# Bias rows and first big loads issued after the first gather has landed

**Profiler page.** One profiled execution on the slowest core, in us unless ns is written; L12 is line 12 of the kernel. 1 busy time (PEld: TensorE's weight loads), 2 busy tenths in 40 slices (PEclk: granted clock), 3 DMA queues, 4 the chain that ended last, 5 costly groups with the idle time before them and its releaser, 6 DMA issues.

```text
span 915.7 us, 18920 instructions
## 1 busy us (share of the span) xinstructions
PE 858.8 (94%) x4964; PEld 662.9 (72%) x4964; DVE 656.2 (72%) x1971; ACT 533.4 (58%) x1724; POOL 225.8 (25%) x401
## 2 busy tenths in 40 slices
PE   4368999999999999999999999999999999999998
PEld 2245778777777878777787877778787777778666
DVE  2457977869686876868687786968678696867654
ACT  1486665666565666656566665756656665656521
POOL 2120232314112231312223231312323141122111
PEclk9558999999999999999999999999999999999999
DMA  5535031220403122030403113040312204031000
GB/s 183 149 118 134 3 71 44 48 67 8 95 12 81 33 51 62 21 82 12 101 12 69 44 31 83 3 99 12 70 43 48 66 8 95 12 81 33 14 12 23
DMA packets 31274, 51.05 MB, mean 56 GB/s; under 512 B 8696, under 2 KB 16888, under 8 KB 31252
## 3 DMA queue, kind: packets, MB, share of 16 engines
q1 hardware_dynamic: 30164, 49.48, 20.8%
q0 software_dynamic: 1088, 1.31, 0.9%
HBM read 9.60 MB, written 8.39 MB: 20 GB/s over the span
## 4 chain that ended last, share of the span: by engine, by line
PE 52%; DVE 15%; issue 14%; ACT 9%; POOL 6%; DMA 2%; DVEq 1%; ACTq 0%; POOLq 0%; SPq 0%
PE ps_acc L1310 11%; PE ps_vec L1235 9%; PE ps_vec L1269 7%; PE ps_s L1170 4%; PE ps_turn L1212 4%; PE ps_acc L1281 3%; POOL shared_a L489 3%; DVE ps_s L835 2%; PE ps_t L1189 2%; ACT ps_s L587 2%; DVE shared_a L885 2%; ACT ps_s L585 2%; POOL e_tok L433 2%; PE ps_o L1249 2%; DVE ps_s L838 2%
## 5 line engine op out<-in xcount | busy, mean ns | idle before, releaser
L854 DVE TENSOR_TENSOR ps_t<-ps_t,mask_t 128x256 f32<-128x256 f32 (+1 forms) x192 | 100.4, 523 | 116.1 <-PE ps_t L1189 78.8
L610 ACT ACTIVATE work<-ps_t 128x512 f32<-128x512 f32 x192 | 115.0, 599 | 100.5 <-DVE ps_t L854 100.5
L585 ACT ACTIVATE ps_s<-ps_s,row_min 128x128 f32<-128x128 f32 x256 | 87.8, 343 | 103.0 <-DVE row_min L838 101.2
L1170 PE MATMUL ps_s<-k_stack,q_stack 96*128 96x256 f32 x512 | 110.4, 306 | 18.4 <-ACT ps_s L587 14.7
L1170 PEld LDWEIGHTS ps_s<-k_stack,q_stack 96*128 96x128 f32 x512 | 90.7, 197 | 43.3 <-ACT ps_s L587 20.9
L838 DVE CUSTOM_DVE_ANT_0 ps_s<-ps_s,mask 128x256 f32<-128x256 f32 x256 | 119.0, 465 | 0.0
L587 ACT ACTIVATE ps_s<-ps_s,row_min 128x256 f32<-128x256 f32 x256 | 114.1, 446 | 0.0
L1269 PE MATMUL ps_vec<-at_h,xt_h 128*128 128x512 f32 x256 | 104.5, 408 | 2.0 <-issue 1.0
L1310 PE MATMUL ps_acc<-bt_h,ut_h 128*128 128x512 f32 x256 | 105.2, 411 | 0.0
L1269 PE MATMUL ps_vec<-at_h,xt_l 128*128 128x512 f32 x256 | 100.8, 394 | 0.0
L1310 PE MATMUL ps_acc<-bt_h,ut_l 128*128 128x512 f32 x256 | 100.6, 393 | 0.0
(11 more groups left out here) (161 smaller groups left out, 2003.9 us busy)
## 6 DMA issues: line engine op xcount, KB each, us to landing
q_stack<-q_h SPq DMA_DIRECT2D x128, 128.0 KB, 2.3
q_stack<-q_l SPq DMA_DIRECT2D x64, 128.0 KB, 2.3
out<-shared_a SPq DMA_DIRECT2D x32, 256.0 KB, 2.1
k_stack<-k_h SPq DMA_DIRECT2D x128, 32.0 KB, 1.8
shared_a<-a_t SPq DMA_DIRECT2D x2, 1024.0 KB, 7.9
k_stack<-k_l SPq DMA_DIRECT2D x64, 32.0 KB, 1.8
shared_a<-b_t SPq DMA_DIRECT2D x2, 1024.0 KB, 5.6
work<-w_q SPq DMA_DIRECT2D x4, 256.0 KB, 3.6
```

Of the source, the lines that this page charges most:

```text
L585: nc.scalar.activation(ps_s[:, h % 2, 0:P], ps_s[:, h % 2, 0:P], ACT.Exp, scale=-1.0, bias=row_min[:, c, g, 0:1], accum_out=row_sum[:, c, ...
L610: nc.scalar.activation(dst.rearrange("p g q -> p (g q)"), ps_t[:, :], ACT.Exp, scale=-1.0).then_inc(prob_ready, 1)
L854: nc.vector.tensor_tensor(tiles, tiles, mask_t[:, :].unsqueeze(1).broadcast_to([P, 2 if j < 2 else GROUP, P]), ALU.add).then_inc(masked, 1)
L1170: mm = nc.tensor.matmul(ps_s[:, h % 2, t * S:(t + 1) * S], q_stack[0:STACK, c, g, t, :], k_stack[0:STACK, c, :], start=True, stop=True)
```

**Timings so far.**

- time, median of 3 runs: 915.48 us (914.87 to 916.01)
- the profiled execution: its own time, its span: 917.48 us, 915.7 us
- busy TensorE, VectorE, ScalarE, GpSimd: 94%, 72%, 58%, 25% of the span
- granted TensorE clock, mean: 0.972
- w_q: 4 loads of 256 KB, median from issue to landing: 3.6 us
- w_k, w_v: 256 KB each, issued at 3.78 and 4.25 us: 5.0 and 5.4 us
- bias rows: 256 KB, issued at 4.80 us: 6.8 us
- w_o: 1 MB, issued at 5.35 us: 9.3 us
- first piece of a_t: 1 MB, issued at 7.14 us: median of two a_t pieces 7.9 us
- ScalarE's high part of w_o (L651): starts at 32.34 us
- first scores on TensorE (L1170): start at 35.46 us

**Reference program.**

```python
h = (emb[x] @ W + b) * sqrt(512)                  # emb 12500 x 75, W 75 x 512
n = layernorm(h)
h = h + attention(n @ Wq, n @ Wk, n @ Wv) @ Wo     # causal window of 256, alibi, softmax
n = layernorm(h)
vecs = einsum('arh,bsh->bsar', A, n)               # 64 arrows of rank 16
routes = one_hot(top_k(norm(vecs), 4)).sum / 4
delta = einsum('bsa,ajr,bsr->bsj', routes, B, einsum('bsa,bsar->bsr', routes, vecs))
h = h + n @ W_ffn.T + bias + delta
```

**Patch.** Before SyncE issues the bias rows, it waits until both halves of block 0's gather have landed (TT is 2, each indirect DMA adds 16 to `gathered`). As SyncE works in order, the first pieces of w_o and a_t, which stand behind the bias rows, are issued after that too.

```diff
             sp.dma_start(w_key, w_k.rearrange("(c p) n -> p c n", p=P)).then_inc(kv_in, 16)
             sp.dma_start(w_value, w_v.rearrange("(c p) n -> p c n", p=P)).then_inc(kv_in, 16)
+
+            sp.wait_ge(gathered, 16 * TT)
             sp.dma_start(bias_rows[:, :], bias.rearrange("(o n) -> o n", o=1).broadcast_to([P, D])).then_inc(bias_in, 16)
 
             def load_piece(i):
```

**Estimate beforehand.** The prediction took TensorE (94% busy) to bound the main loop, with the change acting in the serial start before it: 915.5 us less 4.2 us from the earlier gather, delayed loads costing nothing, gives 911.3 us, range 909.0 to 914.0.

**Effect.** Change in run time: -0.3%.

The changed kernel takes 912.79 us (median of 9 executions, 911.78 to 914.24) against 915.48 us before: a ratio of 0.997, 95% interval 0.996 to 0.998, or 2.7 us less. Timed again in the last experiment it took 912.48 us against 916.09 us, a ratio of 0.9967, 0.9955 to 0.9979, or 3.6 us less. The traced execution is the fastest of its nine (span 910.0 us, own time 911.78 us), and the trace before is of an execution 2 us above its median; so that pair of traces, 5.7 us apart, overstates the change. Each kernel was traced a second time (e4 and e6).

The account below looks back on a forecast made before the run.

Parts of the forecast that it names:

- The excess over an undisturbed gather: Block 0's gather in the serial start: queueing behind loads delays its use by 5.4 us, from about 7.9 to 13.36 us.
- The term that was mis-sized: Serial start: remaining weights through near 8.5 us, embeddings doubled at 9.2 us instead of 13.36, a gain of 4.2 us.
- the chain moves as a whole and the loop keeps the gain: From doubling through products, stacking and first scores into the TensorE-bound loop: the 4.2 us gain reaches the end.
- the late loads cost nothing: Delayed 2.25 MB, issued near 9.5 us: in by about 18 us, before ScalarE's first use of w_o near 28 us.
- The rival: TensorE's set-up all at the slow pace: some 3.3 us come back, 914.6 us; no chance of its own given.

Follow-up runs that it names:

- e4: The kernel before, no edit, traced a second time: span 913.6 us, one execution, 915.42 us.
- e6: The changed kernel, no edit, traced and timed again beside the kernel before: 912.48 us, ratio 0.9967 (0.9955 to 0.9979).

**Why the forecast direction held and its size was too large.**

The main cause of the measured 2.7 us (3.6 us when timed again) is the earlier landing of the first block's gather. The bias rows, w_o and a_t, 2.25 MB together, no longer share the DMA engines with it, so GpSimd doubles the embeddings at 10.16 us instead of 13.36 (9.99 instead of 13.10 in a second pair of traces), and the serial set-up behind it starts that much sooner. Other orders of the loads show it step by step: with only a_t held back the doubling starts at 11.96 us, with w_o and a_t at 10.80, with the bias rows too, which is the change, at 10.16 and 9.99, and with every large load held at 7.77. The other half, that the end hangs on that start, is shown by the changed kernel with its doubling held until w_o had landed: 8.0 us later at the doubling, 8.6 us later at the end.

Point by point:

- The excess over an undisturbed gather was put at 5.4 us, from the next block's gather, which is used 2.90 us after its issue. Right: alone, the first gather landed 2.70 us after its issue, and the doubling at 7.77 us is 5.6 us ahead of 13.36.
- The term that was mis-sized is how much of this the change gives back. The forecast had the query, key and value weights, which stay in front, through by 8.5 us, from 1.5 MB at the 338 and 302 GB/s of the stretch between 4 and 8 us, and the doubling behind them at 9.2 us: 4.2 us gained. In the changed kernel the last of them, w_v, landed at about 10.0 us, the gather at 10.10 and the doubling started at 10.16. That the gather comes in behind the weights was right; the weights' time was not. The sum left out that the loads ramp up (168 GB/s between 2 and 4 us in the changed kernel, 146 before). The kernel before had the better figure: there w_v, issued at 4.25 us and 5.4 us on its way, was in at 9.65 us, and without the three other loads it came no sooner. That leaves 3.1 to 3.2 us.
- That the chain moves as a whole and the loop keeps the gain: right. In the second pair of traces the first scores came 3.4 us earlier, the first store 3.4 us, the end 3.6 us.
- That the late loads cost nothing: right, though they came later than forecast. w_o was in at 18.3 us and taken up at 27.64 us without a wait. a_t, 9.9 us on its way, was in at 20.9 us where the forecast had all three in by about 18, so it overlapped the transfers that stack the folded weights for the first projections; these began at 18.65 us and took 5.44 us to TensorE's next product, 5.52 us before.
- The rival, that an earlier start makes TensorE run the whole set-up at the slow pace of its first products and gives 3.3 us back, did not come about. The first four query products took 2.65 us after 3.41, the next four 1.72 us after 1.90. In the traces where the doubling starts between 9.99 and 10.80 us, the stretch from the first query product to the last takes 4.8 to 5.0 us; in those where it starts at 11.96 us or later, 5.4 to 6.3 us. So the pace went the other way and added to the gain: 0.3 us of the 3.4 us in the second pair of traces. Why the pace goes with the start is not shown.

Single executions of one kernel differ by as much as the change. On one chip those of the kernel before at a mean granted clock of 0.972 have spans of 915.5 us on average (7 of them), those at 0.978 of 911.8 us (5); ten executions on a second chip show no such order. The clock did not bring the gain: its mean over the executions on record is 0.9741 with the change and 0.9747 before, and at equal mean clock the changed kernel is 2.9 us (0.972) and 3.4 us (0.974) shorter. With only a_t held back the gather's gain of 1.1 to 1.4 us did not show in the median: 915.89 us, a ratio of 1.0001, 0.9983 to 1.002. That it was lost in this spread is likely but not shown.

The Trainium skill, "DMA: Bandwidth & Descriptors", section "Issuing engines are not separate DMA queues", states that DMAs of the sync and gpsimd engines run on the same 16 DMA engines and interleave whoever issued them. The traces agree: GpSimd's gather landed 8.29 us after its issue beside SyncE's loads and 2.70 us without them.

**What to carry to other kernels.**

A small transfer that the first stage waits for can be held up by the large loads issued around it, behind it too, even from another queue: here 2.70 us alone became 8.29 us. Hold back the loads that nobody needs yet, with one wait on its landing. Do not hold back those that the next step needs: with the weights held as well the gather landed another 2.4 us sooner, the chain waited 2.64 us for w_q, and the kernel took 913.90 us, no less than the 912.79 and 912.48 us of the change. Size such a change by when the loads that stay in front land in the trace before, ramp included, and compare executions at equal clock where the spread between executions is as large as the change.

**What the runs showed of the hardware that was not expected.**

The gather moves 0.08 MB, yet with w_o and a_t held back it landed only when the last load let in did: 0.1 to 0.2 us behind w_v in the changed kernel, and 0.2 us behind the bias rows where these were let in too. Loads issued behind it held it up as well, though it did not wait for their end: in the kernel before it landed 1.7 us behind the bias rows and 1.3 us ahead of w_o, which was issued after it.

The time is lost before its packets begin. The second half of the gather, issued at 5.01 us, is 16 packets of 2400 B in the traces' DMA records. They begin at 6.9 to 7.2 us with every large load held, at 8.4 to 9.4 us in the first trace of the changed kernel and at 10.0 to 12.7 us in the first trace before, and then take 0.1 to 0.2 us each at the median. The same page of the Trainium skill, section "Queues, rings and completion order", says that each DMA engine takes turns between the queues packet by packet; no run here shows the turns, and why so small a share begins so late stays open.

The granted clock does not tell TensorE's pace in the set-up. It reads 1.00 (2.4 GHz) throughout the stretch of the query products, while the first four of a shape took 3.41 us and the next four 1.90 us in the first trace before, and 3.24 and 1.72 us in the second. Behind the set-up it does tell. Two score products of one shape take 0.78 us at a granted clock of 0.50 and 0.40 us at 1.00 (second trace of the kernel before):

```profile
51.92 0.78 PE L1170 MATMUL ps_s<-k_stack,q_stack 96*128 96x256 f32 x2
...
76.11 0.40 PE L1170 MATMUL ps_s<-k_stack,q_stack 96*128 96x256 f32 x2
```

The stretches (length, busy time and count of TensorE, its weight loads, VectorE, ScalarE and GpSimd, granted clock, DMA share, GB/s) of the second trace of each kernel, first of the kernel before:

```profile
35.00:75.00 40.00, 25.07 (x98) 16.14 (x97) 25.59 (x88) 27.78 (x90) 4.89 (x13) 0.50 0.48 133
75.00:140.00 65.00, 61.21 (x376) 46.89 (x375) 51.89 (x159) 42.18 (x136) 15.44 (x28) 1.00 0.30 74
```

and of the changed kernel:

```profile
35.00:75.00 40.00, 27.04 (x105) 17.71 (x105) 24.89 (x93) 29.24 (x95) 5.64 (x15) 0.54 0.53 152
75.00:140.00 65.00, 62.26 (x383) 47.88 (x383) 51.48 (x151) 42.98 (x140) 16.30 (x30) 1.00 0.24 55
```

From 35 to 75 us the clock stands at or near its lower level, 0.50 (1.2 GHz), in both (0.50 and 0.54), while TensorE is busy for 25 and 27 of the 40 us. It had fallen after a stretch without TensorE work: in the first trace of the changed kernel there is none from 20 to 24 us, and the mean granted clock from 24 to 30 us is 0.75.
